# One block for output projection and context product, spread score biases, an early first group, four banks for the last sums, and low parts moved one block on

### What does this kernel compute?

```python
x = layernorm(x + self_attention(x))              # x: 4 x 512 x 1024, 32 query heads, 8 key/value heads of 32, causal, rotary
def cross(query, kv):                             # kv: 4 x 64 x 1024
    q = (query @ Wq + bq)                         # 32 heads of 128
    k, v = split(kv @ Wkv + bkv)                  # 8 heads of 128 each: the context product
    scores = q . k / sqrt(128)                    # bq . k is the score bias
    return softmax(scores) . v @ Wo + bo
x = layernorm(x + cross(x, ctx))
x = layernorm(x + ffn(x))                         # base matmul and 8 gated rank-16 experts
```

### What was edited?

It does five things. (1) `load_first_group` issues self-attention's first loads from the projection block, once batch 0 is stored. (2) The block of the context product is dissolved into that of the output projection: its loads, high parts and low parts go between the last four output tiles, its matmuls follow the output's; semaphores are cleared ahead of that block. (3) Score biases are 2 matmuls of two batches each per head, after the head's keys, in place of 32 pairs together on doubled keys. (4) The sums of the last pair alternate between the banks of `o_ps` and `gu_ps`. (5) Five of eight low parts of the feed-forward weights are made in the feed-forward block, three on GpSimd before it.

```diff
@@ project_qkv, SyncE, among the stores of the last batch
+                if b == B - 1 and u == 0:
+                    for s in range(2):
+                        sp.wait_ge(stored[s], 16 * NQK)
+                        sp.wait_ge(v_stored[s], 16 * 2)
+                    sp.wait_ge(w_split, 2 * KD)
+                    sp.wait_ge(x_split, (B - 1) * KD)
+                    first_group(sp)
@@ attend
+def load_first_group(sp, g):
+    load_k(sp, g, 0, 0)
+    load_q(sp, g, 0, 0)
+    load_k(sp, g, 1, 1)
+    for j in range(1, GQ):
+        load_q(sp, g, j, 0)
+    load_v(sp, g, 0)
...
-            load_k(0, 0)
-            load_q(0, 0)
-            load_k(1, 1)
-            for j in range(1, GQ):
-                load_q(j, 0)
-            load_v(0)
...
-            pe.wait_ge(zeroed, 3)
             for j in range(GQ):
                 for u in range(UNITS):
                     score(0, 0, 0, j, u, first=True)
             for part in range(2):
                 turn_p(0, 0, part, first=True)
+            pe.wait_ge(zeroed, 3)
@@ project_out_and_context, TensorE, after the 16 output tiles
+            def project(h):
+                i = h // CH
+                pe.wait_ge(wkv_split, i + 1 + (i > 1))
+                if h >= 2:
+                    pe.wait_ge(kv_copied, h - 1)
+                for k in range(KD):
+                    if h == CH and k == HALF:
+                        pe.wait_ge(wkv_split, 3)
+                    for n, (hw, hc) in enumerate(SPLIT3):
+                        last = nc.tensor.matmul(kv_ps[:, h % 2, 0:NB], wkv_part(hw, i)[:, k, h % CH * XD:(h % CH + 1) * XD], ct[hc][:, k, :],
+                                                start=(k == 0 and n == 0), stop=(k == KD - 1 and n == 2))
+                last.then_inc(kv_summed, 1)
+            def score_bias(h):
+                pe.wait_ge(kv_copied, h + 1)
+                for pair in range(B // 2):
+                    last = nc.tensor.matmul(qb_ps[:, pair, h * XG:(h + 1) * XG], kvT[:, h, pair * P:(pair + 1) * P],
+                                            bq[:, h * XG:(h + 1) * XG], start=True, stop=True)
+                last.then_inc(qb_summed, 1)
+            pe.wait_ge(ct_split, 1)
+            pe.wait_ge(b_loaded, 32)
+            for h in range(2 * XKV):
+                project(h)
+                if 1 <= h <= XKV:
+                    score_bias(h - 1)
@@ VectorE (ScalarE's high parts go alike)
-            with dve.Fori(0, B) as b:
+            with dve.Fori(0, LAST) as b:
                 for tt in range(TPB):
+                    tile(b, tt)
+            tile(LAST, 0)
+            dve.wait_ge(ct_hi, 1)
+            nc.vector.tensor_tensor(ct[1][:], ctx_raw, ct[0][:], ALU.subtract).then_inc(ct_split, 1)
+            tile(LAST, 1)
+            wkv_low(0)
+            tile(LAST, 2)
+            add_rows(LAST, 3)
+            for half in range(2):
+                dve.wait_ge(wkv_hi, 2 + half)
+                nc.vector.tensor_tensor(half_of(wkv_part(1, 1), half), half_of(wkv_raw[1], half), half_of(wkv_part(0, 1), half), ALU.subtract).then_inc(wkv_split, 1)
+            measure(LAST, 3)
+            wkv_low(2)
+            normalise(LAST, 3)
+            for i in range(3, NCH):
+                wkv_low(i)
@@ cross_attend
+    spread = lambda n: isinstance(n, int) and n == XPAIRS * HALVES - 1
+        sum_bank = lambda n, t, j: (gu_ps if spread(n) and t % 2 else o_ps)[j][:]
...
-                    pe.wait_ge(added[j], HT * n + t + CR)
+                    pe.wait_ge(added[j], HT * n + t + CR - (1 if spread(n) and t else 0))
...
-            for k in range(W6_POOL, KD):
-                dve.wait_ge(wf_hi, k + 1)
-                nc.vector.tensor_tensor(w6[1][:, k, :], w6_raw[:, k, :], w6[0][:, k, :], ALU.subtract).then_inc(w6_ready, 1)
@@ feed_forward
+W6_POOL = 3
...
+                if first(i, s) and k >= W6_POOL:
+                    pe.wait_ge(w6_ready, k + 1)
...
             for r in range(2):
                 split_x(0, 0, r)
+            for k in range(W6_POOL, KD):
+                nc.vector.tensor_tensor(w[1][:, k, :], w6_raw[:, k, :], w[0][:, k, :], ALU.subtract).then_inc(w6_ready, 1)
@@ decoder_layer
+            c.clear_semaphores()
+            add_row_semaphores(c, raw_rows)
...
+            project_out_and_context(...)
```

More of the change, by code:

```diff
@@ L69, in project_qkv @@
         two = lambda n, credit=0: [sem(f"{n}{s}", credit) for s in range(2)]
+        w = [sb(f"wqkv{n}", [P, KD, NKV * GW], F32R) for n in ("h", "l")]
         w_raw = sb("w_raw", [P, 4, WH])
-        w = [sb(f"wqkv{n}", [P, KD, NKV * GW], F32R) for n in ("h", "l")]
         x_raw = sb("x_raw", [P, 2, L])
@@ L357, with load_q, load_k, load_v @@
 NG = B * NKV
-def attend(nc, c, qs, ks, vs, attended, wo, w_raw, w_loaded):
+ROWS = 3 * HD
+def load_q(sp, g, j, group):
+    at = group * (GQ * HD) + j * HD
+    for r, h in enumerate((0, 1, 0)):
+        sp.dma_start(g["qT"][r * HD:(r + 1) * HD, j, :].bitcast(F32), g["qs"][h, bass.ds(at, HD), :]).then_inc(g["q_loaded"][j], 16)
+def load_k(sp, g, n, group):
+    for r, h in enumerate((0, 0, 1)):
+        sp.dma_start(g["kT"][r * HD:(r + 1) * HD, n, :].bitcast(F32), g["ks"][h, bass.ds(group * HD, HD), :]).then_inc(g["k_loaded"][n], 16)
+def load_v(sp, g, group):
+    sp.dma_start(g["v_raw"][:], g["vs"][bass.ds(group, 1)].rearrange("g (k p) d -> p (g k) d", p=P)).then_inc(g["v_loaded"], 16)
+def load_first_group(sp, g):
[5 more added lines that the diff above has]
+    load_v(sp, g, 0)
+def attend(nc, c, groups, attended, wo, w_raw, w_loaded):
     with ExitStack() as ctx:
@@ L400, in _ @@
         def _(sp):
[L401 to L413, removed]
             def shift(n, half, slot):
@@ L665, in layer_stats, with make_raw_rows @@
     nc.vector.bn_aggr(agg, stats).then_inc(done, 1)
-def make_raw_rows(nc, c, ctx):
+SMALL = 8
+RAW_ROWS = 2 * D + 2 * (D // BANK) * 6 + 6 * SMALL
+def make_raw_rows(nc, ctx):
     sb = lambda n, s: ctx.enter_context(nc.sbuf_tensor(n, s, F32))
@@ L672, in make_raw_rows, with add_row_semaphores @@
     rows.update({n: sb("rows_" + n, [P, 2]) for n in ("std", "rstd", "offset", "cell", "carrier")})
+    return rows
+def add_row_semaphores(c, rows):
     rows.update({n: [c.semaphore(f"rows_{n}{s}") for s in range(2)] for n in ("loaded", "measured", "rooted", "inverted", "normed")})
-    return rows
 def measure_rows(dve, rows, i, s):
@@ L722, in project_out @@
         summed, added, measured, rooted, inverted, finished = two("summed", 1), two("added", 1), sem("measured"), sem("rooted"), sem("inverted"), two("finished")
-        bo_b = w_raw[:, 0, :]
-        wkv_loaded = sem("wkv_loaded")
         bo_loaded, biased, bo_stored = sem("bo_loaded"), two("biased"), two("bo_stored", 16)
+        ctx_loaded, wkv_loaded, b_loaded = sem("ctx_loaded"), [sem(f"wkv_loaded{i}") for i in range(5)], sem("b_loaded")
+        ct_hi, ct_split, wkv_hi, wkv_split = (sem(n) for n in ("ct_hi", "ct_split", "wkv_hi", "wkv_split"))
+        kv_summed, kv_copied, qb_summed, qb_copied = (sem(n) for n in ("kv_summed", "kv_copied", "qb_summed", "qb_copied"))
         block = ctx.enter_context(nc.Block())
         CR = 1
+        chunk = lambda rows: rows.rearrange("p g l -> p (g l)").rearrange("p (k n) -> p k n", k=KD)
+        CG = KD * CW // L
+        bo_b, ctx_raw = w_raw[:, 0, :], chunk(w_raw[:, 1:3])
+        bias, bq = w_raw[:, 7, 0:2 * XKV], w_raw[:, 7, 2 * XKV:2 * XKV + XH]
+        of_wo = lambda k: chunk(w_raw[:, k:k + 2])
+        of_batch = lambda b, half: chunk(attended[:, b * NKV + half * CG:b * NKV + (half + 1) * CG])
+        wkv_raw = [of_wo(3), of_wo(5), of_batch(0, 0), of_batch(0, 1), of_wo(1), of_wo(3), of_batch(LAST, 0), of_batch(LAST, 1)]
+        HALF = KD // 2
+        LOADS = {0: (0, 32), 1: (0, 32), 2: (1, 32), 3: (1, 32), 4: (2, 16), 5: (3, 16), 6: (4, 32), 7: (4, 32)}
+        wkv_part = lambda part, i: w_ring[part][:, (i - 1) % WS] if i else w_first[part][:]
+        half_of = lambda a, half: a[:, half * HALF:(half + 1) * HALF]
         @block.sync
@@ L734, in load, with load_wkv @@
                 sp.dma_start(x_in[:, s], x[bass.ds(b * L + tt * P, P), :]).then_inc(x_loaded[s], 16)
-            def load_wkv(of):
-                for raw, i in of:
-                    sp.dma_start(raw, wkv[:, i * CW:(i + 1) * CW].rearrange("(k p) n -> p k n", p=P)).then_inc(wkv_loaded, 16)
+            def load_wkv(i):
+                sp.dma_start(wkv_raw[i], wkv[:, i * CW:(i + 1) * CW].rearrange("(k p) n -> p k n", p=P)).then_inc(wkv_loaded[LOADS[i][0]], 16)
             load(0, 0)
@@ L745, in _ @@
             load(0, 3)
-            chunks = list(zip(wkv_raw, range(NCH)))
-            sp.dma_start(ctx_raw, ctxT.rearrange("(k p) n -> p k n", p=P)).then_inc(wkv_loaded, 16)
-            load_wkv(chunks[NCH - 2:])
+            sp.dma_start(bias, bkvT).then_inc(b_loaded, 16)
+            sp.dma_start(bq, bqT).then_inc(b_loaded, 16)
+            sp.dma_start(ctx_raw, ctxT.rearrange("(k p) n -> p k n", p=P)).then_inc(ctx_loaded, 16)
```

(231 more changed lines are left out.)

57 lines of the change are left out of this document (23 added, 34 removed).

### What does the profiler show before the change?

One profiled execution on the slowest core, in us unless ns is written; L12 is line 12 of the kernel. 1 busy time (PEld: TensorE's weight loads), 2 busy tenths in 40 slices (PEclk: granted clock), 3 DMA queues, 4 the chain that ended last, 5 costly groups with the idle time before them and its releaser, 6 DMA issues. The chain is left out here.

```text
span 2329.1 us, 39647 instructions
## 1 busy us (share of the span) xinstructions
PE 2229.4 (96%) x12498; PEld 1900.8 (82%) x12498; DVE 1668.5 (72%) x2977; ACT 1103.5 (47%) x2457; POOL 981.1 (42%) x1109
## 2 busy tenths in 40 slices
PE   8999799999999799789999999999999999979997
PEld 7888688888888688787888888877888888869997
DVE  5765499999999544437777777777777777756665
ACT  4212199999999100334343344444434433334342
POOL 4564188888888666112222222212222222232221
PEclk9999899999999899889999999999999999999998
DMA  5443345444444355332221212253222211131111
GB/s 189 153 131 101 106 131 147 113 109 108 109 110 99 133 212 207 147 109 73 72 72 54 72 54 72 90 177 131 71 72 72 72 59 67 56 117 72 63 64 54
DMA packets 134042, 240.07 MB, mean 103 GB/s; under 512 B 50177, under 2 KB 59393, under 8 KB 133985
## 3 DMA queue, kind: packets, MB, share of 16 engines
q1 hardware_dynamic: 127072, 214.17, 29.6%
q10 hardware_dynamic: 6912, 25.17, 2.7%
HBM read 165.87 MB, written 52.43 MB: 94 GB/s over the span
## 5 line engine op out<-in xcount | busy, mean ns | idle before, releaser
L1286 DVE TENSOR_TENSOR acc<-o_ps,acc 128x512 f32<-128x512 f32 x512 | 343.7, 688 | 106.6 <-PE o_ps L1125 99.0
L631 POOL TENSOR_TENSOR probs<-probs,share 128x128 f32<-128x128 f32 (+3 forms) x520 | 359.9, 723 | 78.5 <-DVE share L600 78.5
L1363 POOL TENSOR_TENSOR xp<-xp,xshare 128x512 f32<-128x512 f32 x64 | 66.8, 1044 | 637.0 <-DVE xshare L1275 637.0
L1196 ACT CAST uh<-gu_ps 64x512 fp32r<-64x512 f32 x256 | 148.6, 580 | 305.5 <-PE gu_ps L1085 302.3
L550 ACT ACTIVATE probs<-sc,low 128x128 f32<-128x128 f32 (+3 forms) x524 | 291.4, 602 | 0.0
L1261 DVE TENSOR_TENSOR ul<-gu_ps,uh 64x512 fp32r<-64x512 f32 x256 | 176.3, 689 | 86.2 <-ACT uh L1196 84.5
L604 DVE TENSOR_TENSOR pTl<-tp,pTh 128x512 fp32r<-128x512 f32 (+1 forms) x258 | 210.6, 816 | 6.5 <-ACT pTh L555 1.1
L1125 PE MATMUL o_ps<-uh,xpTh 128*128 128x512 f32 x512 | 207.6, 406 | 4.0 <-DVE acc L1286 3.6
L1095 PE MATMUL s_ps<-x1Th,gh 128*128 128x512 f32 x512 | 208.7, 408 | 1.5 <-DVE x1Tl L1292 0.9
L1356 POOL TENSOR_TENSOR xwol<-xwo_raw,xwoh 128x512 fp32r<-128x512 f32 x128 | 161.6, 1296 | 111.9 <-ACT xwoh L1190 111.9
L1095 PE MATMUL s_ps<-x1Tl,gh 128*128 128x512 f32 x512 | 203.1, 397 | 0.0
(11 more groups left out here) (210 smaller groups left out, 5530.2 us busy)
## 6 DMA issues: line engine op xcount, KB each, us to landing
wq_raw<-in_wqT_dram SPq DMA_DIRECT2D x32, 1024.0 KB, 4.9
xwo_raw<-in_xa_wo_dram SPq DMA_DIRECT2D x32, 1024.0 KB, 4.9
qT<-qs SPq DMA_DIRECT2D x396, 64.0 KB, 1.8
x_raw<-in_xT_dram SPq DMA_DIRECT2D x32, 256.0 KB, 3.1
qs<-qk_hi SPq DMA_DIRECT2D x32, 256.0 KB, 2.0
qs<-qk_lo SPq DMA_DIRECT2D x32, 256.0 KB, 2.0
rest<-both SPq DMA_DIRECT2D x64, 128.0 KB, 2.2
attended<-both SPq DMA_DIRECT2D x64, 128.0 KB, 2.3
```

The source lines that it names most:

```text
L631: nc.gpsimd.tensor_tensor(s, s, share[:, j, q:q + 1].to_broadcast([P, PW[q]]), ALU.mult).then_inc(shared, 1)
L1286: nc.vector.tensor_tensor(a, o_ps[j][:], a, ALU.add).then_inc(added[j], 1)
```

### How long did it take before?

| | |
|---|---|
| median of 3 runs | 2330.93 us (2330.21 to 2331.21) |
| the profiled execution | 2330.84 us, its span 2329.1 us |
| TensorE matmul busy | 2229.4 us (96%) |
| VectorE, ScalarE, GpSimd busy | 1668.5, 1103.5, 981.1 us |
| mean granted TensorE clock | 0.981 |
| projection, self-attention | 0 to 275, 283 to 757 us of the span |
| output projection, context product | 770 to 946, 959 to 1021 us |
| cross-attention, feed-forward | 1022 to 2060, 2066 to 2329 us |

### What was predicted before the run?

The prediction took TensorE, busy 96% of the span, to bound the kernel, with its idle and half-clock time to win. Terms: 27.7 + 8.0 + 2.4 + 5.0 + 1.0 - 1.5 = 42.6 us less, so 2288.3 us, range 2282 to 2296.5.

### Did it help?

Change in run time: -1.8%.

The changed kernel takes 2288.85 us (median of four, 2288.41 to 2289.83) against 2330.63 us beside it: ratio 0.9821, 95% interval 0.9804 to 0.9838, 41.8 us less.

What follows compares the result with a forecast made beforehand.

Steps and rivals of the forecast that it cites:

- Output projection into context product: Last output to last context matmul: splits run beside last output tiles, TensorE goes on without a pause, 27.7 us less.
- the price of the score biases: In the context product: 16 bias matmuls, at the 0.11 us one took at full clock, add 1.8 us.
- Half clock in and behind the bunched biases: Context product: 64 bias matmuls take 10.7 us, clock at half until about 1013; counted within the 27.7 us.
- Start of self-attention: ScalarE's first work, waiting until 289.6 for v, is released by the zeroing ending at 281.6: 8.0 us less.
- Last sums of cross-attention over four banks: Before feed-forward, last seven output tiles: TensorE's 1.40 us sets the pace instead of 1.75 us each, 2.4 us less.
- VectorE's low parts of the weights: Start of feed-forward: VectorE's 5.2 us of low parts run beside the first products instead, 5.0 us less.
- A shorter pause before the feed-forward: Start of feed-forward: the shorter pause saves perhaps 1 us of half clock.
- Clearing semaphores ahead of the output projection: Ahead of the output projection, where TensorE waits for GpSimd: an estimated 1.5 us given back.

### Why was the prediction right?

It forecast 42.6 us less, from TensorE's idle time and half clock where blocks meet: 2288.3 us (2282 to 2296.5); 2288.85 us was measured. The main cause is the pause on TensorE between output projection and context product, which is gone. With the block boundary alone put back, the kernel took 2305.3 us, 16.4 us more, and the stage's stretch from last output to last context matmul 64.2 us instead of 50.0. The sum came out within 0.6 us partly because terms that were too large and too small cancelled:

- Output projection into context product, in one block without a pause: forecast 27.7 us, measured 25.8 (75.8 to 50.0 us; the forecast put the stretch before at 75.6, where its own rows, 945.52 and 1021.32, give 75.8). The mechanism held: the splits ran beside the last output tiles, and the first context matmul started 0.45 us after the last output pair instead of 13.7. The step that failed is the price of the score biases: 16 bias matmuls at 0.11 us each were to add 1.8 us. A float32 product is recorded as two instructions here: 32 products made 64 before, 16 make 32 now, at 0.12 us each 3.9 us, 2.1 more than forecast. The Trainium skill (FP8 and Floating Point Precision, TensorE Precision Notes) says that true float32 takes four passes through the array; the trace shows two instructions for each product, and not how many passes each holds.
- Half clock in and behind the bunched biases, which spreading them avoids: counted in that term, and right. With the changed kernel's own 32 bias instructions put together the clock fell to 0.50 for some 7 us and the kernel took 2292.5 us, 3.7 more (3.1 in this stage); with 64 together 2297.2 us. Spreading them is what keeps the clock: the same 32 instructions, spread, left it at 1.00.
- Start of self-attention, where ScalarE is released by the zeroing on GpSimd and no longer by v's load: forecast 8.0 us, measured 8.8 at ScalarE's first work, of which 0.8 came from a block that started earlier. With the first loads put back behind the barrier the kernel took 2297.9 us, 9.1 more, and ScalarE again waited for v.
- Last sums of cross-attention over four banks, so that TensorE need not wait for VectorE's adds: forecast 2.4 us, measured 3.7 (14.6 to 10.9 us between first and last sum). The forecast took seven tiles at 0.35 us and left out the second tile's wait of 1.15 us in the kernel before, when VectorE is still busy with low parts and row statistics: the spare banks cover that too.

```profile
2047.57 0.50 PE L1125 MATMUL o_ps<-uh,xpTh 128*128 128x512 f32 x1 [1.15 <-DVE acc L1286]
```

- VectorE's low parts of the weights, moved into the feed-forward block: forecast 5.0 us, measured 4.5 (6.6 to 2.1 us between last sum and first transposition). VectorE no longer ends the block; GpSimd does, with three low parts of 2.67 us each that start when the second row tile is normalised. With the two banks and these low parts both put back as they were the kernel took 2298.5 us, 9.6 more.
- A shorter pause before the feed-forward saves 1 us of half clock: half true. The first transpositions ran at full clock (four in 0.63 us instead of 1.09) and the first feed-forward matmul came 4.15 us after the first transposition instead of 5.07, but the first matmuls ran at 1.2 GHz as before (three in 1.34 us), and the next transposition waited 1.2 us for VectorE, busy with the deferred low parts:

```profile
2028.70 8.66 DVE L1722 TENSOR_TENSOR wfl<-wf_raw,wfh 128x1162 fp32r<-128x1162 f32 x5
...
2038.59 0.59 ACT L1586 CAST x2Th<-x2T_ps 128x512 fp32r<-128x512 f32 x1 [6.95 <-DVE nthr L1726]
2039.21 0.69 DVE L1637 TENSOR_TENSOR x2Tl<-x2T_ps,x2Th 128x512 fp32r<-128x512 f32 x1 [0.65 <-ACT x2Th L1586]
...
2040.05 0.63 PE L1530 MATMUL x2T_ps<-ident,rows 128*128 128x128 f32 x4 [1.23 <-DVE x2Tl L1637]
```

  The whole feed-forward, from its first transposition to the end, came out 0.2 us longer, so this term is 0.
- Clearing semaphores ahead of the output projection: forecast 1.5 us given back, measured 0.8: TensorE's wait there grew from 12.4 us, as the row of the kernel before has it, to 13.2 us.

```profile
769.71 1.22 PE L800 MATMUL out_ps<-woh,oTh 128*128 128x512 f32 x2 [12.40 <-POOL oTl L768]
```

- Not forecast: 1.1 us lost in cross-attention. In the changed kernel's profiled execution the clock fell to 0.50 in its first transpositions:

```profile
987.00:989.00 2.00, 1.03 (x9) 0.85 (x9) 0.00 (x0) 0.47 (x1) 0.00 (x0) 1.00 0.00 0
989.00:991.00 2.00, 0.94 (x8) 0.73 (x7) 1.27 (x2) 1.07 (x2) 1.14 (x4) 0.93 0.72 178
991.00:993.00 2.00, 2.00 (x11) 2.00 (x10) 0.70 (x2) 1.17 (x2) 0.00 (x0) 0.50 0.89 358
993.00:995.00 2.00, 2.00 (x14) 1.80 (x12) 0.95 (x2) 0.88 (x3) 0.00 (x0) 0.72 0.71 176
```

  It did not before, nor in four of the five other kernels run, whose code there is the same. From the last context matmul to the first sum matmul of cross-attention the two traces with the fall take 46.1 us and the five others 44.7 to 44.8, so it cost 1.4 us, of which later work gave 0.3 back. The three executions of the changed kernel that have no trace took 0.8 to 1.4 us less than the profiled one, at a mean clock of 0.990 to 0.992 instead of 0.989, so the fall may be missing in them. Why it comes is open; no run here shows it.

The two parts of the main stage, taken one at a time, do not make up the whole: the block boundary alone put back costs 14.2 us in the stage and 64 bunched instructions 6.7 us, 20.9 of 25.8. The kernel before had more of each. Its pause was 1.0 us longer (the semaphores were cleared in it); the clock stayed at half for 6.1 us behind it, against 4.3 us with the boundary alone; and the second stretch of half clock lasted from about 999.4 to 1013.1, 13.7 us, against 6.9 us with 64 bunched alone. At 0.44 us lost per us of half clock (context matmuls start 0.21 us apart instead of 0.12) these three are an estimated 1.0, 0.8 and 3.0 us, and 20.9 + 4.8 = 25.7. Why the second stretch is longer when both stand together is open.

### What carries over to other kernels?

On an engine that is 96% busy, look for time where blocks meet: list, from the timeline, every link between the last instruction of one block and the first of the next, and ask which of them can run beside the last tiles. Put narrow matmuls in small groups between wide ones: 32 of them cost their own 0.12 us each, 3.9 us, either way, and in one row some 3 us more by the half clock that follows. Count instructions in the trace rather than calls in the source before multiplying by a duration.

### What did the runs show of the hardware?

- TensorE's clock can fall while the engine is busy without a gap. In a row of 32 matmuls of 4 columns it fell to 0.50 after 2.4 us and was back at 1.00 6.8 us later; in a row of 64 it fell after 5.2 us and was back after 6.9 us. Pairs of bias products (4 instructions) after each head left it at 1.00 through 50 us. The Trainium skill (TensorE: Matmul & The Clock Gate, The HAM clock gate) says that the gate goes by how busy the array has recently been. The busy time of the profile does not show it here, as it was 3.00 us in each 3 us before, during and after the fall.
- When the clock falls at the same code differs between runs of neighbouring kernels: the transpositions at the start of cross-attention ran at full clock in five of the seven traces and at half in part in two.
